# Hop 2 of a graph layer with the hi and lo halves of z as one 512-column product

## The chip, the cores and the metric

The kernel runs on one core of a Trainium2 chip. Its engines are TensorE (PE: matmuls; PEld: the loads of their stationary operand), VectorE (DVE), ScalarE (ACT), GpSimd (POOL) and the DMA queues, issued here by SyncE (SP). Each engine works through its own list of instructions in order and waits on semaphores. The metric is the device time of one execution in microseconds; before the change it is 675.03, the median of three runs.

## The reference, cut to what matters

Eight batches of 1024 nodes with 256 features go through two graph layers with layer norms. The first layer, written out here without batch index, is where the change lies:

```python
alpha = A * exp(leaky_relu(sj[None, :] + si[:, None] + ab))
transition = alpha / (alpha.sum(-1, keepdims=True) + 1e-12)
H, Xk = 0, x
for k in range(3):
    H = H + Xk @ Wk[k] + bk[k]
    Xk = transition @ Xk
x1 = layernorm(x + relu(H))
```

The second layer forms q, k and v from x1, sums `(q k^T / 8) * adj` over each row, takes a softmax of these sums over the nodes, multiplies v by it, and a second layer norm follows: `layernorm(x1 + w * v)`.

## The kernel before

The first layer is evaluated from the inside: with unnormalised weights a = alpha up to a row factor, y = x Wk[2], z = x Wk[1] + transition y (**hop 1**), and H = x Wk[0] + biases + transition z (**hop 2**). Each fp32 operand of a product is split into two fp32r halves, hi (rounded) and lo (the rest), and a product is the sum of three: hi hi, hi lo, lo hi. `mm3` (L1051) issues these three matmuls, L1053 to L1055.

A batch is cut into 8 tiles of 128 rows. Hop 2 of one tile (`hop2_tile`, L1142) is 8 steps over `jt`, each one `mm3` of 256 columns into the bank `hop[it % 2]` of 512 columns, of which it uses the left half. `z_cat[:, jt, :]` holds z_hi in columns 0 to 255 and z_lo in 256 to 511, side by side. The two banks alternate: tile `it` waits for `h_done` of tile `it - 2` (L1145). DVE empties a tile with one instruction, `xw = hop * rinv + xw` (L985), which raises `h_done`.

Batches overlap in slots. In slot s, the front half works on batch f = s (its y, its alpha weights), the back half on batch g = s - 1 (hop 1, hop 2, the second layer), and the tail on batch g - 1. There are slots 0 to 9; slots 2 to 7 are one loop. Hop 2 of batches 0 to 6 runs in slots 1 to 7, where a front half exists (`front` is true); that of batch 7 runs in slot 8 without one. On PE a slot with both halves is hop 1, the `xw2` products, hop 2, and then a hand-written sequence: transposes of x1 in blocks (`x1_transpose`), the `xw10` products of the next batch, the q and k products (`qk_half`), the scores and the v tiles.

The order on each engine is written out by hand. For DVE in this stretch:

- The **alpha units** (`alpha_unit`, L807, instruction L813) form 16 blocks of 128 x 512 weights of the next batch, `m_unit`. Each then goes through ACT (`a_hi_unit`, L584, a cast) and POOL (`a_lo_unit`, L417, the rest). The table `M_AT_HOP2` (L151) says which units stand behind which tile of hop 2: 0, 2, 2, 2, 2, 2, 1, 1; the last four, `range(12, UNITS)` (L1016), stand after hop 2.
- Behind each tile come the statistics of the tile before (`x1_stats`, L928), which need ACT's relu (L695) and POOL's residual add (L511). Behind tile 4 also the moments of the first four tiles.
- After hop 2: the lo part of the transposed block 0 (`x1t_lo_part`, L828; ACT has made the hi part in L628), statistics and moments (L850), block 1, four normalisations (`normalise_x1`, L821, which wait for POOL's `norm_scale`), the four alpha units, then the lo parts of q and k of the first half (`qk_lo_part(g, front, 0)`, L835 and L838), and later the scores.

PE's `xw10` of tile 6 (L1156; its wait is in L1160) writes the bank `misc`, the one from which `qk_lo_part(.., 0)` reads, and so waits for `qk_lo_done`.

Of the kernel before, what the change touches and what calls it, by code (L numbers as in the profile page):

```python
# [9 lines left out]
ALU = mybir.AluOpType  # L10
# [8 lines left out]
def bass_gnn_pair(nc, xT, x, adj, adjT, vecs, Wv0T, Wk2, Wk10, bk, WqkT, WvT, out):  # L19
# [13 lines left out]
    B, N, D = x.shape  # L33
    NT = N // P
# [7 lines left out]
    UNITS = NH * NT  # L42
# [9 lines left out]
    with ExitStack() as ctx:  # L52
        def sb(name, shape, dt=F32):
            return ctx.enter_context(nc.sbuf_tensor(name, shape, dt))

        def psum(name, shape):
            return ctx.enter_context(nc.psum_tensor(name, shape, F32))

        def sem(name):
            return ctx.enter_context(nc.semaphore(name))  # L60


        a_hi = sb("a_hi", [P, NT, N], F32R)
        a_lo = sb("a_lo", [P, NT, N], F32R)
# [5 lines left out]
        z_cat = sb("z_cat", [P, NT, 2 * D], F32R)  # L70
        xw = sb("xw", [P, NT, 2 * D])
# [20 lines left out]
        rinv = sb("rinv", [P, NT, 2])  # L92
# [25 lines left out]
        hop = [psum(f"hop{i}", [P, 512]) for i in range(2)]  # L118
# [29 lines left out]

        LO_AT_HOP2 = ((), (), (), (), (0, 1), (2,), (3,), (4,))
        M_AT_FIRST = ((0, 1), (2, 3), (4, 5), (6, 7), (8, 9), (10, 11), (12,), (13,))  # L150
        M_AT_HOP2 = ((), (0, 1), (2, 3), (4, 5), (6, 7), (8, 9), (10,), (11,))  # L151
        XW_AT_FIRST = (0, 1, 2, 4, 6, 8, 9, 10)
        LO_LEFT = sum(len(us) for us in LO_AT_HOP2)

# [67 lines left out]
        z_done = sem("z_done")  # L222
        y_lo_done = sem("y_lo_done")
        h_done = sem("h_done")
        stats_done = sem("stats_done")
        aggr_done = sem("aggr_done")
        var_done = sem("var_done")
# [28 lines left out]
        def nth(batch, per_batch, c):  # L256

            return batch * per_batch + c
# [491 lines left out]
        def _(dve):  # L750
            V = nc.vector
# [18 lines left out]
            for a in range(2):  # L770
                last = V.tensor_tensor(c_prod[:, a * DC:(a + 1) * DC], vec_cols[:, a:2 * DC:2],
                                       vec_cols[:, 2 * DC:3 * DC], ALU.mult)
# [7 lines left out]
            for k, (a, coef) in enumerate(zip(U_OF, COEF)):  # L780
                if a is not None:
                    last = V.tensor_scalar(w2_hi[:, :, D + k], u_psum[:, :, a], coef, None, ALU.mult)
            step(last)
            for k, (a, coef) in enumerate(zip(U_OF, COEF)):
                if a is not None:
                    last = V.scalar_tensor_tensor(w2_lo[:, :, D + k], u_psum[:, :, a], coef,
                                                  w2_hi[:, :, D + k].bitcast(F32), ALU.mult, ALU.subtract)
            last.then_inc(s_w2_ready, 1)
            dve.wait_ge(c_done, 1)
            for k in (0, 1, 5):  # L790
                last = V.tensor_scalar(c_add[:, k:k + 1], c_psum, COEF[k], None, ALU.mult)
# [24 lines left out]
            def normalise_x1(g, front, n):  # L816
                if n == TPH:
                    dve.wait_ge(shift_done, nth(g, 2, 2))
                elif n == NT - 2:
                    dve.wait_ge(shift_done, nth(g, 2, 2 if front else 3))  # L820
                V.tensor_scalar(xn[:, n, :], xn[:, n, :], rstd[:, n:n + 1], shift[:, n:n + 1],  # L821
                                ALU.mult, ALU.add).then_inc(x1_dve, 1)

            def x1t_lo_part(g, front, i):
                cols = slice(256 * i, 256 * i + 256)
                dve.wait_ge(x1t_hi_done, nth(g, 4, i + 1))
                hi, lo = x1t(front)
                V.tensor_tensor(lo[:, :, cols], x1t_bank(front, i)[:, :].rearrange("p (c n) -> p c n", c=DC),  # L828
                                hi[:, :, cols].bitcast(F32), ALU.subtract).then_inc(x1t_lo_done, 1)
# [60 lines left out]
            def pair_moments(g, i):  # L890

                pair = slice(2 * i, 2 * i + 2)
                dve.wait_ge(stats_done, nth(g, NT, 2 * i + 2))
                V.memset(var_e[:, pair], EPS)
                for n in (2 * i, 2 * i + 1):
                    V.bn_aggr(mv[:, n, :], stats[:, n, :]).then_inc(aggr_done, 1)
                dve.wait_ge(aggr_done, nth(g, NT, 2 * i + 2))
                V.tensor_scalar(n_mean[:, pair], mv[:, pair, 0], -1.0, None, ALU.mult)
                V.tensor_tensor(var_e[:, pair], mv[:, pair, 1], var_e[:, pair], ALU.add).then_inc(var_done, 1)
# [32 lines left out]
            def slot(s, front, back, tail):  # L932
                f, g, t = s, s - 1, s - 2
# [39 lines left out]
                for it in range(NT):  # L973
                    if back:

                        if it == 0:
                            dve.wait_ge(bias_done, nth(g, NT, NT))
                        if not front and it == NT - 1:
                            pair_moments(g, 2)
                            x1t_lo_part(g, front, 0)  # L980
                            x1t_lo_part(g, front, 1)
                            normalise_x1(g, front, 4)
                            normalise_x1(g, front, 5)
                        dve.wait_ge(hop_done, nth(g, 2 * NT, NT + it + 1))
                        V.scalar_tensor_tensor(xw[:, it, D:2 * D], hop[it % 2][:, 0:D], rinv[:, it, 0:1],  # L985
                                               xw[:, it, D:2 * D], ALU.mult, ALU.add).then_inc(h_done, 1)
                        if it:
                            x1_stats(g, it - 1)
                        if it == 4:
                            dve.wait_ge(stats_done, nth(g, NT, TPH))  # L990
                            moments(g, 0, aggr_done, var_done)
                    if front:
                        for u in (M_AT_HOP2 if back else M_AT_FIRST)[it]:
                            alpha_unit(f, u)
# [15 lines left out]
                if front:  # L1010
                    dve.wait_ge(stats_done, nth(g, NT, NT))
                    moments(g, 1, aggr_done, var_done)
                    x1t_lo_part(g, front, 1)
                    for n in range(TPH, NT):
                        normalise_x1(g, front, n)
                    for u in range(12, UNITS):  # L1016
                        alpha_unit(f, u)
                    qk_lo_part(g, front, 0)
                    x1t_lo_part(g, front, 2)
                    x1t_lo_part(g, front, 3)  # L1020
                    score_unit(g, 0)
                    score_unit(g, 1)
                    qk_lo_part(g, front, 1)
                    for u in range(2, SU):
                        score_unit(g, u)
                else:
                    pair_moments(g, 3)
                    qk_lo_part(g, front, 0)
                    normalise_x1(g, front, 6)
                    normalise_x1(g, front, 7)  # L1030
                    x1t_lo_part(g, front, 2)
                    score_unit(g, 0)
                    x1t_lo_part(g, front, 3)
                    for u in range(1, TPH):
                        score_unit(g, u)
                    qk_lo_part(g, front, 1)
                    for u in range(TPH, SU):
                        score_unit(g, u)
# [9 lines left out]
        def _(pe):  # L1048
            mm = nc.tensor.matmul

            def mm3(o, l_hi, l_lo, r_hi, r_lo, first, last):  # L1051

                mm(o, l_hi, r_hi, start=first, stop=False)  # L1053
                mm(o, l_hi, r_lo, start=False, stop=False)  # L1054
                return mm(o, l_lo, r_hi, start=False, stop=last)  # L1055
# [10 lines left out]
            for c in range(DC):  # L1066
                for k in range(DC):
                    last = mm(u_psum[:, c, :], wv0_T[:, k, c * P:(c + 1) * P], vec_cols[:, 2 * k:2 * k + 2],
                              start=(k == 0), stop=(k == DC - 1))
# [69 lines left out]
                    last = mm(o[:, 0:YL], a_lo[:, jt, rows], y_cat[:, jt, 0:YL], start=False, stop=(jt == NT - 1))  # L1139
                last.then_inc(hop_done, 1)  # L1140

            def hop2_tile(g, it):  # L1142

                if it >= 2:
                    pe.wait_ge(h_done, nth(g, NT, it - 1))  # L1145
                else:
                    pe.wait_ge(z_done, nth(g, NT, NT + it - 1))
                o, rows = hop[it % 2], slice(it * P, (it + 1) * P)
                for jt in range(NT):
                    if it == 0:  # L1150
                        pe.wait_ge(z_lo_done, nth(g, NT, jt + 1))
                    last = mm3(o[:, 0:D], a_hi[:, jt, rows], a_lo[:, jt, rows], z_cat[:, jt, 0:D],
                               z_cat[:, jt, D:2 * D], jt == 0, jt == NT - 1)
                last.then_inc(hop_done, 1)

            def xw10(f, back, nt):  # L1156
# [97 lines left out]
            def slot(s, front, back, tail):  # L1254
                f, g, t = s, s - 1, s - 2
# [30 lines left out]
                if back:  # L1286
                    for it in range(NT):
                        if not front and it == NT - 1:
                            x1_transpose(g, front, 0)
                            x1_transpose(g, front, 1)  # L1290
                        hop2_tile(g, it)
                        if front and it == 0:
                            si_four_rows(f, 1)

# [87 lines left out]
```

## Time and profile before

| | us |
|---|---|
| median of 3 runs (lowest, highest) | 675.03 (674.66, 675.31) |
| the profiled execution | 674.38 |
| its span, first to last instruction | 672.6 |
| PE busy | 655.1 (97%) |
| DVE busy | 440.3 (65%) |
| POOL busy | 389.7 (58%) |
| ACT busy | 353.4 (53%) |

Times in the trace count from the start of the span. A matmul's duration in the trace includes its way through the array, and neighbours overlap, so what a matmul costs in a run of them is the distance from one start to the next, not its listed duration. The rows come from slot 3 (batch 2 in the back half) unless another time is shown.

### The profile page before, as it was taken

How to read it: one execution, taken by the hardware profiler on the slowest of the kernel's cores; microseconds unless marked ns; L12 is line 12 of the kernel's file. 1: busy time of each engine (PE TensorE's matmuls, PEld its weight loads, DVE VectorE, ACT ScalarE, POOL GpSimd, SP SyncE). 2: the span in 40 equal slices, each digit the busy share in tenths (PEclk: the TensorE clock that was granted, in tenths of full speed). 3: DMA queues.
4: the chain of work that ended last, by engine and by line, in shares of the span. 5: the costliest groups of instructions: out<-in, count | busy, mean ns of one | idle time of the engine just before them, and what ended most of it. 6: DMA issues, size and time to landing. Idle time of an engine off the chain costs nothing.

```text
span 672.6 us, 14813 instructions
## 1 busy us (share of the span) xinstructions
PE 655.1 (97%) x4778; PEld 621.1 (92%) x4778; DVE 440.3 (65%) x1355; ACT 353.4 (53%) x858; POOL 389.7 (58%) x443
## 2 busy tenths in 40 slices
PE   8999999999999999999999999999999999999991
PEld 8899989999899988999899998999989999899980
DVE  5726775768747677466765676666775767746476
ACT  6914683347735385364752648425683347714243
POOL 5995778417863388534875267842778417834303
PEclk9999999999999999999999999999999999999996
DMA  8535517255361734537153561625617254322231
GB/s 311 174 94 184 194 57 257 65 180 167 110 204 62 229 114 129 183 93 264 49 183 129 156 234 47 215 85 184 202 53 253 69 166 177 113 75 94 96 118 70
DMA packets 63354, 98.16 MB, mean 146 GB/s; under 512 B 5672, under 2 KB 25824, under 8 KB 63328
## 3 DMA queue, kind: packets, MB, share of 16 engines
q1 hardware_dynamic: 62912, 97.57, 44.5%
q8 instruction: 14, 0.23, 0.1%
q10 hardware_dynamic: 416, 0.27, 0.1%
q14 instruction: 12, 0.10, 0.0%
HBM read 89.39 MB, written 8.42 MB: 145 GB/s over the span
## 4 chain that ended last, share of the span: by engine, by line
PE 95%; ACT 2%; DVE 1%; issue 1%; DMA 0%; POOL 0%; DVEq 0%
PE hop L1053 9%; PE hop L1055 9%; PE hop L1054 9%; PE hop L1138 9%; PE hop L1137 9%; PE hop L1139 8%; PE gen L1053 8%; PE gen L1055 8%; PE gen L1054 8%; PE misc L1053 2%; PE misc L1055 2%; PE misc L1054 2%; PE si_b L1251 2%; PE si_b L1252 2%; PE hop L1251 2%; PE hop L1252 2%
## 5 line engine op out<-in xcount | busy, mean ns | idle before, releaser
L423 POOL TENSOR_TENSOR a_lo<-m_unit,a_hi 128x512 fp32r<-128x512 f32 x128 | 164.0, 1300 | 32.1 <-ACT a_hi L589 21.0
L1053 PE MATMUL hop<-z_cat,a_hi 128*128 128x256 f32 x512 | 144.8, 283 | 0.0
L1055 PE MATMUL hop<-z_cat,a_lo 128*128 128x256 f32 x512 | 144.1, 281 | 0.0
L1054 PE MATMUL hop<-z_cat,a_hi 128*128 128x256 f32 x512 | 144.1, 281 | 0.0
L1138 PE MATMUL hop<-y_cat,a_hi 128*128 128x258 f32 x480 | 136.0, 283 | 0.0
L1137 PE MATMUL hop<-y_cat,a_hi 128*128 128x258 f32 x480 | 135.8, 283 | 0.0
L1139 PE MATMUL hop<-y_cat,a_lo 128*128 128x258 f32 x480 | 134.3, 280 | 0.0
L511 POOL TENSOR_TENSOR xn<-xw,xn 128x256 f32<-128x256 f32 x64 | 47.3, 739 | 93.2 <-ACT xw L695 93.2
L1054 PEld LDWEIGHTS hop<-z_cat,a_hi 128*128 128x128 f32 x512 | 96.4, 188 | 0.0
L1055 PEld LDWEIGHTS hop<-z_cat,a_lo 128*128 128x128 f32 x512 | 96.4, 188 | 0.0
L1053 PEld LDWEIGHTS hop<-z_cat,a_hi 128*128 128x128 f32 x512 | 96.4, 188 | 0.0
L1139 PEld LDWEIGHTS hop<-y_cat,a_lo 128*128 128x128 f32 x480 | 91.4, 190 | 0.0
L1138 PEld LDWEIGHTS hop<-y_cat,a_hi 128*128 128x128 f32 x480 | 90.6, 189 | 0.0
L1137 PEld LDWEIGHTS hop<-y_cat,a_hi 128*128 128x128 f32 x480 | 90.1, 188 | 0.0
L813 DVE SCALAR_TENSOR_TENSOR m_unit<-si_b,factor,m_unit 128x512 f32<-128x512 f32 x128 | 88.8, 738 | 0.9 <-DMA m_unit<-adjT_dram 0.9
L491 POOL TENSOR_TENSOR z_cat<-xw,z_cat 128x256 fp32r<-128x256 f32 x64 | 46.6, 738 | 71.9 <-ACT z_cat L663 70.9
L663 ACT CAST z_cat<-xw 128x256 fp32r<-128x256 f32 x64 | 25.9, 408 | 115.9 <-DVE xw L916 115.9
L589 ACT CAST a_hi<-m_unit 128x512 fp32r<-128x512 f32 x128 | 79.4, 635 | 1.3 <-DVE m_unit L813 1.1
L695 ACT ACTIVATE xw<-xw 128x256 f32<-128x256 f32 x64 | 26.7, 417 | 89.8 <-DVE xw L985 89.8
L985 DVE SCALAR_TENSOR_TENSOR xw<-hop,rinv,xw 128x256 f32<-128x256 f32 x64 | 30.9, 482 | 65.0 <-PE hop L1055 64.9
L1053 PE MATMUL gen<-w_hi,xt_hi 128*128 128x512 f32 (+1 forms) x208 | 73.4, 353 | 0.0
L1055 PE MATMUL gen<-w_hi,xt_lo 128*128 128x512 f32 (+1 forms) x208 | 71.3, 343 | 0.0
(191 smaller groups left out, 1523.7 us busy)
## 6 DMA issues: line engine op xcount, KB each, us to landing
m_unit<-adjT_dram SPq DMA_DIRECT2D x128, 256.0 KB, 4.6
stage<-adj_dram SPq DMA_DIRECT2D x128, 256.0 KB, 4.2
stage<-xT_dram SPq DMA_DIRECT2D x32, 256.0 KB, 3.8
xn<-x_dram SPq DMA_DIRECT2D x16, 512.0 KB, 5.1
out_dram<-v_sb SPq DMA_DIRECT2D x14, 512.0 KB, 3.2
xw<-si_dram SPq DMA_DIRECT2D x14, 256.0 KB, 3.5
out_dram<-v_sb SPq DMA_DIRECT2D x3, 256.0 KB, 2.1
xw<-Wk_dram SPq DMA_DIRECT2D x1, 512.0 KB, 5.6
```

The source lines that it names most:

```text
L423: TT(a_lo[:, jt, cols], m_unit[:, u % MR, :], a_hi[:, jt, cols].bitcast(F32), ALU.subtract)\
L491: TT(z_cat[:, it, D:2 * D], xw[:, it, 0:D], z_cat[:, it, 0:D].bitcast(F32), ALU.subtract)\
L511: TT(xn[:, it, :], xw[:, it, D:2 * D], xn[:, it, :], ALU.add).then_inc(res_done, 1)
L589: nc.scalar.copy(a_hi[:, jt, h * HALF:(h + 1) * HALF], m_unit[:, u % MR, :]).then_inc(a_hi_act, 1)
L813: V.scalar_tensor_tensor(m_unit[:, u % MR, :], si_b[h][:, :], factor[:, jt, 0:1], m_unit[:, u % MR, :], ALU.max, ALU.mult).then_inc(m_done, 1)
L985: V.scalar_tensor_tensor(xw[:, it, D:2 * D], hop[it % 2][:, 0:D], rinv[:, it, 0:1], xw[:, it, D:2 * D], ALU.mult, ALU.add).then_inc(h_done, 1)
L1053: mm(o, l_hi, r_hi, start=first, stop=False)
L1054: mm(o, l_hi, r_lo, start=False, stop=False)
L1055: return mm(o, l_lo, r_hi, start=False, stop=last)
L1137: mm(o[:, 0:YL], a_hi[:, jt, rows], y_cat[:, jt, 0:YL], start=(jt == 0), stop=False)
L1138: mm(o[:, 0:YL], a_hi[:, jt, rows], y_cat[:, jt, YL:2 * YL], start=False, stop=False)
L1139: last = mm(o[:, 0:YL], a_lo[:, jt, rows], y_cat[:, jt, 0:YL], start=False, stop=(jt == NT - 1))
```

## The change

In hop 2 of batches 0 to 6 a step now issues two matmuls: a_hi times the whole 512 columns of `z_cat` (z_hi beside z_lo), and a_lo times z_hi into the left half. The left half of the bank then holds hi hi + lo hi, the right half hi lo. DVE adds the right half first (a new instruction, which raises the new semaphore `h_half`), waits for it, and then adds the left half as before. The alpha units behind the tiles become 0, 2, 1, 2, 1, 2, 1, 1, and six instead of four stand after hop 2. Hop 2 of batch 7 keeps the old form.

```diff
-        M_AT_HOP2 = ((), (0, 1), (2, 3), (4, 5), (6, 7), (8, 9), (10,), (11,))
+        M_AT_HOP2 = ((), (0, 1), (2,), (3, 4), (5,), (6, 7), (8,), (9,))
...
                         dve.wait_ge(hop_done, nth(g, 2 * NT, NT + it + 1))
+                        if front:
+                            V.scalar_tensor_tensor(xw[:, it, D:2 * D], hop[it % 2][:, D:2 * D], rinv[:, it, 0:1],
+                                                   xw[:, it, D:2 * D], ALU.mult, ALU.add).then_inc(h_half, 1)
+                            dve.wait_ge(h_half, nth(g, NT, it + 1))
                         V.scalar_tensor_tensor(xw[:, it, D:2 * D], hop[it % 2][:, 0:D], rinv[:, it, 0:1],
                                                xw[:, it, D:2 * D], ALU.mult, ALU.add).then_inc(h_done, 1)
...
-                    for u in range(12, UNITS):
+                    for u in range(10, UNITS):
                         alpha_unit(f, u)
...
-            def hop2_tile(g, it):
+            def hop2_tile(g, front, it):
...
-                    last = mm3(o[:, 0:D], a_hi[:, jt, rows], a_lo[:, jt, rows], z_cat[:, jt, 0:D],
-                               z_cat[:, jt, D:2 * D], jt == 0, jt == NT - 1)
+                    if front:
+                        mm(o[:, :], a_hi[:, jt, rows], z_cat[:, jt, :], start=(jt == 0), stop=False)
+                        last = mm(o[:, 0:D], a_lo[:, jt, rows], z_cat[:, jt, 0:D], start=False, stop=(jt == NT - 1))
+                    else:
+                        last = mm3(o[:, 0:D], a_hi[:, jt, rows], a_lo[:, jt, rows], z_cat[:, jt, 0:D],
+                                   z_cat[:, jt, D:2 * D], jt == 0, jt == NT - 1)
```

On DVE, behind tiles 3 and 4 of hop 2 (`xw<-hop` empties a tile, `m_unit` is an alpha unit, BN_STATS to `var_e` are statistics and moments), before:

```order
L985 SCALAR_TENSOR_TENSOR xw<-hop,rinv,xw 128x256
L930 BN_STATS stats<-xn 128x6
L813 SCALAR_TENSOR_TENSOR m_unit<-si_b,factor,m_unit 128x512 x2
L984 REGISTER_ALU
L985 SCALAR_TENSOR_TENSOR xw<-hop,rinv,xw 128x256
L930 BN_STATS stats<-xn 128x6
L853 MEMSET var_e 128x4
L855 BN_AGGR mv<-stats 128x2 x4
L857 TENSOR_SCALAR n_mean<-mv 128x4
L858 TENSOR_TENSOR var_e<-mv,var_e 128x4
L813 SCALAR_TENSOR_TENSOR m_unit<-si_b,factor,m_unit 128x512 x2
```

and the same place now:

```order
L987 SCALAR_TENSOR_TENSOR xw<-hop,rinv,xw 128x256
L990 SCALAR_TENSOR_TENSOR xw<-hop,rinv,xw 128x256
L931 BN_STATS stats<-xn 128x6
L814 SCALAR_TENSOR_TENSOR m_unit<-si_b,factor,m_unit 128x512 x2
L985 REGISTER_ALU
L987 SCALAR_TENSOR_TENSOR xw<-hop,rinv,xw 128x256
L990 SCALAR_TENSOR_TENSOR xw<-hop,rinv,xw 128x256
L931 BN_STATS stats<-xn 128x6
L854 MEMSET var_e 128x4
L856 BN_AGGR mv<-stats 128x2 x4
L858 TENSOR_SCALAR n_mean<-mv 128x4
L859 TENSOR_TENSOR var_e<-mv,var_e 128x4
```

Each tile has two emptying instructions, and behind tile 4's moments one alpha unit follows instead of two.

On DVE after hop 2, from the second transposed block (`z_cat<-hop`) through the normalisations (`xn`) and alpha units to the split of q and k (`q_lo`, `k_cat`), before:

```order
L828 TENSOR_TENSOR z_cat<-hop,z_cat 128x2x256
L821 TENSOR_SCALAR xn<-xn,rstd,shift 128x256 x4
L813 SCALAR_TENSOR_TENSOR m_unit<-si_b,factor,m_unit 128x512 x4
L835 TENSOR_TENSOR q_lo<-misc,q_hi 64x512
L838 TENSOR_TENSOR k_cat<-misc,k_cat 64x512
```

and now (the first batch's slot in both cases):

```order
L829 TENSOR_TENSOR z_cat<-hop,z_cat 128x2x256
L819 ISA
L822 TENSOR_SCALAR xn<-xn,rstd,shift 128x256 x4
L814 SCALAR_TENSOR_TENSOR m_unit<-si_b,factor,m_unit 128x512 x6
L836 TENSOR_TENSOR q_lo<-misc,q_hi 64x512
L839 TENSOR_TENSOR k_cat<-misc,k_cat 64x512
```

Six alpha units instead of four stand between the normalisations and the split of q and k; the rest of the order is unchanged.

## Rows read from the trace of the kernel before

**Rows 1.** The page: busy us (share) xinstructions; chain that ended last, by engine.

```profile
PE 655.1 (97%) x4778; PEld 621.1 (92%) x4778; DVE 440.3 (65%) x1355; ACT 353.4 (53%) x858; POOL 389.7 (58%) x443
...
PE 95%; ACT 2%; DVE 1%; issue 1%; DMA 0%; POOL 0%; DVEq 0%
```

**Rows 2.** Waits of PE, whole span: line, releaser: us in total, times, longest.

```profile
PE misc L1272 <- DVE w_max L1043: 2.1, 1, 2.1
...
PE misc L1053 <- DVE xt_lo L828: 0.2, 1, 0.2
```

**Rows 3.** One hop 2: us, PE, PEld, DVE, ACT, POOL, PEclk, DMA; PE's timeline.

```profile
217.45:240.51 23.06, 23.06 (x197) 23.06 (x196) 14.54 (x35) 11.28 (x27) 10.22 (x14) 1.00 0.71 227
...
221.13 0.28 PE L1053 MATMUL hop<-z_cat,a_hi 128*128 128x256 f32 x1
...
239.64 0.28 PE L1053 MATMUL hop<-z_cat,a_hi 128*128 128x256 f32 x1
```

**Rows 4.** Timeline of PE after hop 2: transposes, `xw10`, scores, v.

```profile
242.17 0.60 PE L1186 MATMUL hop<-ident,xn 128*128 128x128 f32 x4
...
246.74 0.39 PE L1053 MATMUL gen<-w_hi,xt_hi 128*128 128x512 f32 x1
...
250.61 0.39 PE L1055 MATMUL gen<-w_hi,xt_lo 128*128 128x512 f32 x1
...
259.13 0.39 PE L1251 MATMUL si_b<-k_cat,q_hi 128*128 128x512 f32 x1
...
259.84 0.39 PE L1252 MATMUL si_b<-k_cat,q_lo 128*128 128x512 f32 x1
260.06 0.28 PE L1053 MATMUL gen<-wv_hi,z_cat 128*128 128x256 f32 x1
...
260.77 0.40 PE L1251 MATMUL hop<-k_cat,q_hi 128*128 128x512 f32 x1
```

**Rows 5.** Timeline of DVE in hop 1, row sum and its reciprocal.

```profile
197.15 0.22 DVE L904 SCALAR_TENSOR_TENSOR rsum<-hop,factor 128x2 f32<-128x2 f32 x1 [1.64 <-PE hop L1139]
197.40 0.17 DVE L909 RECIPROCAL rinv<-rsum 128x2 f32<-128x2 f32 x1
```

**Rows 6.** Timeline of DVE in hop 2, emptying of tile 3 (idle before, releaser).

```profile
229.16 0.48 DVE L985 SCALAR_TENSOR_TENSOR xw<-hop,rinv,xw 128x256 f32<-128x256 f32 x1 [0.73 <-PE hop L1055]
```

**Rows 7.** Timeline of DVE after hop 2.

```profile
240.55 0.48 DVE L985 SCALAR_TENSOR_TENSOR xw<-hop,rinv,xw 128x256 f32<-128x256 f32 x1 [0.84 <-PE hop L1055]
...
242.51 0.69 DVE L828 TENSOR_TENSOR z_cat<-hop,z_cat 128x512 fp32r<-128x512 f32 x1 [0.50 <-ACT z_cat L628]
...
245.63 1.39 DVE L821 TENSOR_SCALAR xn<-xn,rstd,shift 128x256 f32<-128x256 f32 x4 [0.78 <-POOL shift L441]
246.94 2.72 DVE L813 SCALAR_TENSOR_TENSOR m_unit<-si_b,factor,m_unit 128x512 f32<-128x512 f32 x4
249.57 0.67 DVE L835 TENSOR_TENSOR q_lo<-misc,q_hi 64x512 fp32r<-64x512 f32 x1
250.27 0.69 DVE L838 TENSOR_TENSOR k_cat<-misc,k_cat 64x512 fp32r<-64x512 f32 x1
```

**Rows 8.** Weight load of `xw10` tile 6; the same and the k split in slot 7.

```profile
251.60 0.19 PEld L1053 LDWEIGHTS misc<-w_hi,xt_hi 128*128 128x128 f32 x1
...
573.12 0.69 DVE L838 TENSOR_TENSOR k_cat<-misc,k_cat 64x512 fp32r<-64x512 f32 x1
...
574.46 0.19 PEld L1053 LDWEIGHTS misc<-w_hi,xt_hi 128*128 128x128 f32 x1
```

**Rows 9.** Timeline of ACT after hop 2: relu of tile 7, copy of block 0.

```profile
241.07 0.42 ACT L695 ACTIVATE xw<-xw 128x256 f32<-128x256 f32 x1 [1.92 <-DVE xw L985]
...
241.90 0.58 ACT L628 CAST z_cat<-hop 128x512 fp32r<-128x512 f32 x1
```

**Rows 10.** Timeline in the last batch: a DVE release and PE's weight load.

```profile
645.42 0.69 DVE L828 TENSOR_TENSOR xt_lo<-gen,xt_hi 128x512 fp32r<-128x512 f32 x1
...
646.16 0.19 PEld L1053 LDWEIGHTS misc<-xt_hi,wqk_hi 128*128 128x128 f32 x1 [0.59 <-DVE xt_lo L828]
```

More of the change, by code:

```diff
@@ L224, in bass_gnn_pair @@
         h_done = sem("h_done")
+        h_half = sem("h_half")
         stats_done = sem("stats_done")
@@ L1290, in slot @@
                             x1_transpose(g, front, 1)
-                        hop2_tile(g, it)
+                        hop2_tile(g, front, it)
                         if front and it == 0:
```

## The prediction

> **What bounds the kernel now.** I read the page first: TensorE (PE) is busy 655.1 of 672.6 us and the chain that ended last runs on PE for 95% of the span [rows 1]. Then the waits of PE alone: six entries, one time each, from 2.1 us down to 0.2, on lines that belong to the start or the last batch [rows 2]. So between them PE never waits: every slot is a sequence of matmuls at full clock (the window of one hop 2 has PEclk 1.00, the upper of its two levels, 2.4 GHz) [rows 3]. What the kernel gains is PE time saved in a slot, and what it loses is any wait put into one. The slots repeat: the same instruction (first weight load of `xw10` of tile 6) starts at 251.60 and 574.46, four slots of 80.72 us apart [rows 8]. I work out one slot and multiply by seven, since hop 2 runs seven times with the new code (batches 0 to 6).
>
> **The change part by part.** *Matmuls, on the path.* Before, a step (one `jt`) is three products of 256 columns. From 221.13 to 239.64 there are 52 steps: 18.51 / 52 = 0.356 us a step, 0.1186 a product [rows 3]. At 2.4 GHz 256 columns are 0.1067, so a product costs some 0.012 beyond its columns. Now a step is one product of 512 and one of 256. The trace has no such step, but it has both widths. 512 columns: `xw10` of tiles 3 to 5 is 18 products from 246.74, the last at 250.61, so 3.87 / 17 = 0.2276; four score products from 259.13 to 260.06 give 0.2325; a score product followed by a 256-column one takes 0.22 (259.84 to 260.06). 256 columns: six from 260.06 to 260.77 give 0.118 [rows 4]. A new step is thus 0.2276 + 0.118 = 0.346, with ends of 0.34 (0.22 + 0.12) and 0.3505 (0.2325 + 0.118). I take 0.346, the long unbroken run. Saved: 0.0099 x 64 steps = 0.63 us a slot, **4.4 us** in seven (2.4 to 7.1).
>
> The trace shows 0.0119 us beyond the columns for each narrow product. The Trainium skill ("TensorE: Matmul & The Clock Gate", section "Back-to-back issue gap") puts the isolated gap at columns over 2.4 GHz plus about 2.5 ns. By it a step would fall from 327.5 to 325.0 ns, an estimate of 1.1 us saved in all, and the time would be about 682.6. The rows disagree with its level (356 against 327.5).
>
> *The second emptying step, on VectorE (DVE).* `h_done` of a tile now comes after two instructions of 0.48, the second waiting for the first's own signal. How long a DVE instruction that waits for its predecessor lags is seen at the row sum and its reciprocal: ends 197.37, next begins 197.40, so 0.03 [rows 5]. Price: 0.51 us later for each `h_done`. Inside hop 2 this is covered: PE needs `h_done` of a tile only two tiles on, one whole tile (8 x 0.346 = 2.77) after its product ended, and it comes after 0.04 + 0.99. DVE's own load of a two-unit tile was the period, 8 x 0.356 = 2.85, minus 0.73 idle: 2.12 [rows 6]; plus 0.4 to 0.5 for the extra step it is 2.6, under 2.77. The new spread puts one unit on tile 4, which also has the moments. The transposes of the second block wait for tile 7's `h_done` too, at 242.17 [rows 4]; it would come at 241.54, 0.6 early. So the cover holds, at a cost of zero; without it the tile period would become DVE's.
>
> The trace shows that an instruction without a wait starts 0.09 before its predecessor ends (four alpha units, 246.94 + 2.72 against 249.57) [rows 7], and one with a wait 0.03 after it. The Trainium skill ("VectorE: DVE Perf Modes", section "The DRAIN you can't avoid") says that a semaphore between chained instructions costs nothing extra. By it the step would cost 0.39 and the forecast be 0.8 us lower; here the rows say 0.12 each.
>
> *After hop 2 the cover is thin.* Tile 7's product ends at 240.51. The DVE then empties it (240.55), does an alpha unit, splits the first transposed block (242.51), forms the moments, normalises (245.63, released by POOL's shift), does the alpha units (246.94) and splits q and k (249.57, 250.27), ending at 250.96 [rows 7]. PE has `xw10` of tile 6 next in its queue, which waits for exactly that (`qk_lo_done`, same bank `misc`), and loads its weights at 251.60: **slack 0.64 us**. In the last such slot it is 573.81 against 574.46, 0.65 [rows 8].
>
> Two things push the end of this chain. First, the late `h_done`: ACT's relu of tile 7 begins at 241.07, right behind it, after 1.92 us of idleness, and ACT's copy of the transposed block (241.90) stands behind the relu and one cast [rows 9]. The DVE's split at 242.51 waited 0.50 for that copy [rows 7], so it moves by the full 0.51, the moments and POOL's shift with it. Secondly, six alpha units stand ahead of `qk_lo_part(0)` instead of four: (249.57 - 246.94) / 4 = 0.66 each, so 1.32. The two moved units leave hop 2, where DVE was idle anyway, so they give nothing back. Together 1.83; minus the slack 0.64, plus 0.05 from DVE's end to the weight load, as in the last batch (645.42 + 0.69 = 646.11, load at 646.16) [rows 10]: a PE wait of 1.24 us a slot, **8.7 us** in seven. Behind the waiting `xw10(6)` stand the scores, `qk_half(1)` and all V tiles; nothing there has idle PE time to give back, so the wait is a loss in full. The alpha units 10 and 11 are needed later by ACT (its `a_hi` 10 stands behind the copies of blocks 2 and 3), so they cost no one else.
>
> Sum: 672.6 of span + 8.7 - 4.4 = 676.9, with the 1.8 outside the span 678.7 against 674.38. The median of the runs shown is 0.65 above the profiled one, so I forecast **679.3**. With the step's ends (gain 7.1 or 2.4) it is 676.6 to 681.3.
>
> **The rivals.** *A, the emptying is absorbed:* the 0.50 that DVE idled before 242.51 swallows the extra step, if ACT's copy doesn't move. Then only the alpha units count: 1.32 - 0.64 + 0.05 = 0.73, 5.1 in seven, net +0.7: 675.7. Against it: the copy stands behind the relu on ACT. *B, faster:* a wide product costs its columns alone and the narrow one behind it is loaded in its shadow, so that a step is 768 columns at 2.4 GHz, 0.320. Saved 0.036 x 448 = 16.1, net -7.4: 667.6. It decides for faster from a step below 0.356 - 8.7 / 448 = 0.3365. Against it: the runs of both widths lie over their columns, by 0.011 (0.118 against 0.1067) and 0.014 (0.2276 against 0.2133). *C, the wide product saves next to nothing:* 512 columns run like the score products or worse, a step of 0.3505 to 0.356, gain 0 to 2.4: 681.3 to 683.7, middle 682.5. For it: the score's weights alternate as a_hi and a_lo do. This is also the side on which the rule of the skill's TensorE page lies. *D, hop 2 becomes DVE's:* if alpha units ran slower beside the two emptyings, by over 0.1 us each, the two-unit tiles would run past 2.77 and, once the lag is over 1.7 us, PE would wait there as well; a few tenths a slot more, about 684. The one-unit tiles in between, with 0.8 us to spare, speak against it.
>
> **How the numbers follow.** Forecast (676.6 to 681.3) 0.63; A 0.12; B 0.07; C 0.13; D 0.05. A measurement of this kernel tells some 0.2%, 1.35 us, from no change: same is 673.7 to 676.4. Faster is B and a corner of A, 0.09; same is most of A and the low edge of the forecast, 0.13; slower the rest, 0.78. The range 674.5 to 683.5 takes in the forecast, A and nearly all of C, and leaves out B, D and edges, somewhat under 0.2.
>
> **What would show it.** In the profile after: steps of 512 + 256 in hop 2 with starts 0.346 apart (0.34 to 0.3505 keeps the forecast; 0.32 is B); no PE wait inside hop 2 (else D); a new entry in PE's waits, `xw10` on `misc` released by DVE's k_cat, seven times, 1.2 us each (0.7 is A); the k_cat split ending 12.3 us after hop 2's last product instead of 10.45. I am wrong if that entry is missing or under 0.5 us a slot, or if a step falls below 0.3365.

## The result and the profile after

The changed kernel takes 681.91 us (680.55 to 682.07, five runs) against 674.93 (674.42 to 675.31, five runs): ratio 1.0096, interval 1.0085 to 1.0107, so 5.7 to 7.2 us slower. The forecast was 679.3 in 674.5 to 683.5. The profiled execution took 680.55 with a span of 678.8, 6.2 above the span before.

The page first, busy time and the chain that ended last, as in [rows 1]:

```profile
PE 655.8 (97%) x4330; PEld 598.7 (88%) x4330; DVE 467.9 (69%) x1411; ACT 353.5 (52%) x858; POOL 389.6 (57%) x443
...
PE 83%; DVE 11%; ACT 3%; POOL 2%; issue 2%; ACTq 0%; POOLq 0%; DVEq 0%
```

PE has 448 instructions fewer (7 x 64), yet the chain now leaves PE for 17% of the span, most of it on DVE. PE's busy time even grows a little, 655.1 to 655.8: part of the stalls that follow lies within the listed duration of the product before them and counts as busy. Where the time goes the waits tell; of PE (line, releaser, us in total, times, longest), against [rows 2]:

```profile
PE misc L1058 <- DVE k_cat L839: 5.5, 7, 0.8
PE misc L1281 <- DVE w_max L1048: 2.1, 1, 2.1
```

and of the weight loads:

```profile
PEld misc L1058 <- DVE k_cat L839: 7.2, 7, 1.1
...
PEld misc L1058 <- DVE z_cat L829: 1.9, 6, 0.3
```

The new entry at the head is the forecast one: `xw10` of tile 6 on bank `misc`, released by DVE's k split (`k_cat`, the lo part of k), seven times. The view counts only the time after the last product's listed end, so the 0.8 isn't the loss, which is worked out below. A second entry, loads on `misc` released by the split of a transposed block (`z_cat`), six times 0.3, was not in the forecast: it is the first q and k product.

One hop 2 by stretch, as in [rows 3] (us; PE, PEld, DVE, ACT, POOL busy; PEclk; DMA):

```profile
218.97:241.69 22.72, 22.72 (x133) 19.95 (x132) 16.91 (x40) 11.30 (x27) 9.72 (x13) 1.00 0.69 229
```

and its steps by PE's timeline:

```profile
225.73 0.39 PE L1158 MATMUL hop<-z_cat,a_hi 128*128 128x512 f32 x1
225.96 0.28 PE L1159 MATMUL hop<-z_cat,a_lo 128*128 128x256 f32 x1
...
240.48 0.39 PE L1158 MATMUL hop<-z_cat,a_hi 128*128 128x512 f32 x1
```

Hop 2 is 22.72 us instead of 23.06: the change saves 0.34 a slot. From 225.73 to 240.48 are 42 steps, 14.75 / 42 = 0.351; the wide product has 0.23 of it, the narrow one 0.12. The waits of PE have no entry inside hop 2.

Behind hop 2 (last product ends 241.69), DVE, answering [rows 6] in its first row (it comes after a tile with two units: 0.16 idle now instead of 0.73) and [rows 7] in the others:

```profile
227.69 0.48 DVE L987 SCALAR_TENSOR_TENSOR xw<-hop,rinv,xw 128x256 f32<-128x256 f32 x1 [0.16 <-PE hop L1159]
...
241.73 0.48 DVE L987 SCALAR_TENSOR_TENSOR xw<-hop,rinv,xw 128x256 f32<-128x256 f32 x1 [0.28 <-PE hop L1159]
242.25 0.48 DVE L990 SCALAR_TENSOR_TENSOR xw<-hop,rinv,xw 128x256 f32<-128x256 f32 x1
...
244.21 0.69 DVE L829 TENSOR_TENSOR z_cat<-hop,z_cat 128x512 fp32r<-128x512 f32 x1 [0.49 <-ACT z_cat L629]
...
247.34 1.38 DVE L822 TENSOR_SCALAR xn<-xn,rstd,shift 128x256 f32<-128x256 f32 x4 [0.79 <-POOL shift L442]
248.63 4.04 DVE L814 SCALAR_TENSOR_TENSOR m_unit<-si_b,factor,m_unit 128x512 f32<-128x512 f32 x6
252.59 0.67 DVE L836 TENSOR_TENSOR q_lo<-misc,q_hi 64x512 fp32r<-64x512 f32 x1
253.29 0.69 DVE L839 TENSOR_TENSOR k_cat<-misc,k_cat 64x512 fp32r<-64x512 f32 x1
```

ACT's relu of tile 7 and its copy of block 0, as in [rows 9]:

```profile
242.77 0.42 ACT L696 ACTIVATE xw<-xw 128x256 f32<-128x256 f32 x1 [1.70 <-DVE xw L990]
...
243.60 0.58 ACT L629 CAST z_cat<-hop 128x512 fp32r<-128x512 f32 x1
```

and PE's loads, as in [rows 8], with the first product of the next hop 2:

```profile
246.60 0.19 PEld L1058 LDWEIGHTS misc<-z_cat,wqk_hi 128*128 128x128 f32 x1 [0.32 <-DVE z_cat L829]
...
254.04 0.19 PEld L1058 LDWEIGHTS misc<-w_hi,xt_hi 128*128 128x128 f32 x1 [1.05 <-DVE k_cat L839]
...
300.62 0.39 PE L1158 MATMUL hop<-z_cat,a_hi 128*128 128x512 f32 x1
```

The split ends at 253.98, 12.29 us after hop 2; before it was 10.45. The weight load follows 0.06 later, 12.35 after hop 2 instead of 11.09: 1.26 us lost a slot. The first products of hop 2 in slots 3 and 4 start at 218.97 and 300.62: a slot of 81.65 where it was 80.71 (217.45 to 298.16), that is +1.26 - 0.34 with 0.02 left over. From slot 1's hop 2 to slot 8's it is 6.5 us in all, 0.93 a slot. The span grew by 6.2, because slot 1's hop 2, before which nothing was changed, began 0.33 earlier in this execution (55.69 against 56.02).

### The profile page after: what moved, and what is told of

Same layout as the page of the kernel before. It is cut to its first block, busy times and chain, and to the rows that moved or that the text cites. A ratio compares the mean times of both kernels' runs of the same rounds, so it can differ in the third digit from the quotient of the medians.

```text
span 678.8 us, 13973 instructions
## 1 busy us (share of the span) xinstructions
PE 655.8 (97%) x4330; PEld 598.7 (88%) x4330; DVE 467.9 (69%) x1411; ACT 353.5 (52%) x858; POOL 389.6 (57%) x443
## 4 chain that ended last, share of the span: by engine, by line
PE 83%; DVE 11%; ACT 3%; POOL 2%; issue 2%; ACTq 0%; POOLq 0%; DVEq 0%
PE hop L1158 15%; PE hop L1143 9%; PE hop L1142 8%; PE hop L1144 8%; PE hop L1159 8%; PE gen L1058 5%; PE gen L1060 5%; PE gen L1059 5%; DVE m_unit L814 4%; PE si_b L1260 2%; PE si_b L1261 2%; PE misc L1058 2%; PE hop L1260 2%; PE hop L1261 2%; PE misc L1060 2%; PE misc L1059 2%
## 5 line engine op out<-in xcount | busy, mean ns | idle before, releaser
L1158 PE MATMUL hop<-z_cat,a_hi 128*128 128x512 f32 x448 | 158.2, 395 | 0.0
L1159 PE MATMUL hop<-z_cat,a_lo 128*128 128x256 f32 x448 | 126.6, 283 | 0.0
L1158 PEld LDWEIGHTS hop<-z_cat,a_hi 128*128 128x128 f32 x448 | 84.1, 188 | 18.8
L1159 PEld LDWEIGHTS hop<-z_cat,a_lo 128*128 128x128 f32 x448 | 84.2, 188 | 0.0
L1059 PE MATMUL gen<-w_lo,xt_hi 128*128 128x512 f32 (+1 forms) x208 | 71.1, 342 | 0.0
L905 DVE SCALAR_TENSOR_TENSOR rsum<-hop,factor 128x2 f32<-128x2 f32 x64 | 14.0, 220 | 79.9 <-PE hop L1144 71.3
L847 DVE SCALAR_TENSOR_TENSOR stage<-si_b,stage 128x512 f32<-128x512 f32 x64 | 42.3, 689 | 20.1 <-PE si_b L1261 20.1
```

Source lines behind the costliest of these rows:

```text
L1158: mm(o[:, :], a_hi[:, jt, rows], z_cat[:, jt, :], start=(jt == 0), stop=False)
L1159: last = mm(o[:, 0:D], a_lo[:, jt, rows], z_cat[:, jt, 0:D], start=False, stop=(jt == NT - 1))
```

## The experiments

The theory was the sum of the prediction: a gain per step, and a loss where a chain on DVE outgrows a slack of 0.64 us. The rivals to be told apart: that one of the two additions (the second emptying step, the two units moved) does it alone; that DVE's load in hop 2 or its total is what counts, not its order. "Slot" in the table is the distance between the first products of hop 2 in slots 3 and 4; "split" is the end of the k split, counted from the end of hop 2; ratios are to the kernel before, timed again beside each kernel. Slots and splits are read from one execution each.

| kernel | product | emptying | late units | slot | split | ratio (95%) |
|---|---|---|---|---|---|---|
| before | narrow | 1 step | 4 | 80.71 | 10.46 | |
| changed | wide | 2 | 6 | 81.65 | 12.29 | 1.0096 (1.0085 to 1.0107) |
| `wide_old_spread` | wide | 2 | 4 | 80.56 | 10.98 | 0.9986 (0.9977 to 0.9995) |
| `narrow_new_spread` | narrow | 1 | 6 | 81.46 | 11.78 | 1.0080 (1.0066 to 1.0094) |
| `narrow_two_steps` | narrow | 2 | 6 | 82.01 | 12.29 | 1.0126 (1.0111 to 1.0142) |
| `two_steps_old_spread` | narrow | 2 | 4 | 80.93 | 10.98 | 1.0022 (1.0013 to 1.0031) |
| `wide_split_early` | wide | 2 | 6, 2 behind the split | 80.58 | 10.97 | 0.9986 (0.9976 to 0.9996) |
| `five_later` | wide | 2 | 5 | 81.25 | 11.91 | 1.0064 (1.0050 to 1.0077) |
| `five_later_tile6_light` | wide | 2 | 5 | 81.01 | 11.63 | 1.0034 (1.0022 to 1.0046) |
| `wide_act_copy_first` | wide | 2 | 4 | 80.42 | 10.64 | 0.9965 (0.9952 to 0.9979) |

**The old spread with the wide product.**

```diff
-        M_AT_HOP2 = ((), (0, 1), (2,), (3, 4), (5,), (6, 7), (8,), (9,))
+        M_AT_HOP2 = ((), (0, 1), (2, 3), (4, 5), (6, 7), (8, 9), (10,), (11,))
...
-                    for u in range(10, UNITS):
+                    for u in range(12, UNITS):
```

> The wide product and the emptying in two steps stay, the alpha units are spread as in the kernel before (twelve behind the tiles of hop 2, four later). Theory (the six late alpha units carry the loss): the DVE chain behind hop 2 is late by the emptying alone, 0.5 us, under the 0.64 of slack at xw10 of tile 6, so PE's wait there is gone in all seven slots; the gain of the wide product, 7 x 0.34 = 2.4, stays; the short wait at the first q and k product, seen in the changed kernel with some 0.18 us a slot, stays too (1.3). About 1.1 below the kernel before, 673.8. Rival (DVE can't carry twelve units and two emptyings in hop 2): two-unit tiles take 2.6 and tile 4 with its moments some 3.2 against a period of 2.82, PE waits for h_done inside hop 2, and the time is not below the kernel before.

674.27 us against 675.21: the loss is gone and 0.9 are won. Its DVE at the end of hop 2 (end of the last product 240.23), and PE's loads for the first q and k product (245.14) and for `xw10` of tile 6 (251.48):

```profile
239.31 0.73 DVE L814 SCALAR_TENSOR_TENSOR m_unit<-si_b,factor,m_unit 128x512 f32<-128x512 f32 x1
240.26 0.48 DVE L987 SCALAR_TENSOR_TENSOR xw<-hop,rinv,xw 128x256 f32<-128x256 f32 x1 [0.22 <-PE hop L1159]
...
245.14 0.19 PEld L1058 LDWEIGHTS misc<-z_cat,wqk_hi 128*128 128x128 f32 x1 [0.32 <-DVE z_cat L829]
...
247.17 2.73 DVE L814 SCALAR_TENSOR_TENSOR m_unit<-si_b,factor,m_unit 128x512 f32<-128x512 f32 x4
249.80 0.67 DVE L836 TENSOR_TENSOR q_lo<-misc,q_hi 64x512 fp32r<-64x512 f32 x1
250.51 0.70 DVE L839 TENSOR_TENSOR k_cat<-misc,k_cat 64x512 fp32r<-64x512 f32 x1
...
251.48 0.19 PEld L1058 LDWEIGHTS misc<-w_hi,xt_hi 128*128 128x128 f32 x1
```

The split ends at 251.21, 0.27 before the load: no wait there. DVE reaches tile 7 with 0.22 to spare, so it carries twelve units beside two emptyings each, and the new spread wasn't needed for hop 2. The margin is thin: in slot 6 of the same execution ACT's copy of `si_b` waited for a transfer until 474.91, 15.7 us into hop 2 where slot 3 has 14.4. The delay passed by the relu to POOL's residual add and on to DVE, which emptied tile 7 0.32 late, and that slot took 80.85:

```profile
474.91 0.59 ACT L583 COPY si_b<-xw 128x512 f32<-128x512 f32 x1 [2.73 <-DMA xw<-si_dram]
...
481.25 0.43 DVE L931 BATCH_NORM_STATS2 stats<-xn 128x6 f32<-128x256 f32 x1 [0.91 <-POOL xn L512]
```

The wait at the first q and k product (245.14) stays, and eats part of the 0.34.

**The new spread alone.** The same two lines, the other way round, in the kernel before.

> The kernel before with the new spread of the alpha units alone (ten behind the tiles, six later); three narrow products and one emptying as before. Theory: the two units, 2 x 0.66 = 1.32, less the slack of 0.64, plus 0.05 give a PE wait of 0.73 us a slot at xw10 of tile 6, 5.1 in seven: 680.0. Rival (the emptying in two steps is what delays PE): no wait, 675.0 within 0.5.

680.69 against 675.21, with one emptying step and narrow products. In its trace, slot 3 (hop 2 ends at 242.56):

```profile
248.98 4.04 DVE L813 SCALAR_TENSOR_TENSOR m_unit<-si_b,factor,m_unit 128x512 f32<-128x512 f32 x6
253.64 0.69 DVE L838 TENSOR_TENSOR k_cat<-misc,k_cat 64x512 fp32r<-64x512 f32 x1
...
254.39 0.19 PEld L1053 LDWEIGHTS misc<-w_hi,xt_hi 128*128 128x128 f32 x1 [0.70 <-DVE k_cat L838]
```

So moving two units is the larger part of the loss, by itself 0.75 a slot, 5.3 in seven and 5.5 in the runs, against 5.1 expected.

**The split earlier in DVE's list.** The changed kernel with

```diff
-                    for u in range(10, UNITS):
+                    for u in range(10, 14):
                         alpha_unit(f, u)
                     qk_lo_part(g, front, 0)
+                    for u in range(14, UNITS):
+                        alpha_unit(f, u)
```

> The changed kernel, with its ten and six alpha units, but the split of q and k stands behind the fourth of the six late units and not behind the sixth. Theory (the place of the split in DVE's list carries the loss, not DVE's load): the split ends 10.97 us after hop 2 instead of 12.29, PE loads the weights of xw10 of tile 6 at 11.1, the wait there is gone: the same as with the old spread, 673.8. Rival (the two moved units are missing somewhere else too, so the wait moves to the first score, which needs all sixteen): PE waits at the first score instead, by up to 0.7 us a slot, 678 to 679.

674.31: the same as with the old spread, with DVE's load as in the changed kernel. The last two units stand behind the split and end at 252.15. The first score starts at 252.51 without a wait, and of the new waits only the short one at the first q and k product is left (six times, 2.1 us of weight-load idle in all):

```profile
250.02 0.69 DVE L839 TENSOR_TENSOR k_cat<-misc,k_cat 64x512 fp32r<-64x512 f32 x1
250.74 1.41 DVE L814 SCALAR_TENSOR_TENSOR m_unit<-si_b,factor,m_unit 128x512 f32<-128x512 f32 x2
```

So the order costs, not the amount of work.

**Three narrow products with everything else as changed.**

```diff
-                        mm(o[:, :], a_hi[:, jt, rows], z_cat[:, jt, :], start=(jt == 0), stop=False)
+                        mm(o[:, 0:D], a_hi[:, jt, rows], z_cat[:, jt, 0:D], start=(jt == 0), stop=False)
+                        mm(o[:, D:2 * D], a_hi[:, jt, rows], z_cat[:, jt, D:2 * D], start=False, stop=False)
```

> The changed kernel with its emptying in two steps and its spread, but three products of 256 columns a step: a_hi times z_hi into the left half, a_hi times z_lo into the right half, a_lo times z_hi into the left half. Only the width differs from the changed kernel. Theory (one product fewer is worth 0.0035 to 0.004 us a step): 7 x 64 steps give back 1.6 to 2.4, so 683.5 to 684.3. Rival (the width itself does nothing or costs): 681.9 or less.

683.88, a ratio 0.0030 above the changed kernel's, 2.0 us; by the traces 82.01 against 81.65 a slot, 0.36 or 2.5 in seven. The wide product is a gain, at the small end of what I had given it.

**The emptying in two steps alone.** The same three products in the kernel with the old spread.

> Three products of 256 columns as in the kernel before, but the a_hi times z_lo product goes to the right half of the bank, so that DVE empties in two steps; the alpha units are spread as in the kernel before. Only the emptying differs from the kernel before. Theory: PE doesn't wait inside hop 2 and not at xw10 of tile 6, only at the first q and k product, 0.16 to 0.18 us a slot: 1.2 above the kernel before, 676.4. Rival (the emptying is wholly covered, or, on the other side, DVE can't carry it with twelve units): 675.2, or over 678 with waits for h_done in hop 2.

676.60 against 674.97. Its weight loads wait on `misc` for the split of a block, and no longer for the k split:

```profile
PEld misc L1058 <- DVE z_cat L829: 2.0, 6, 0.3
```

Hop 2 is 23.06 as before, so DVE's second step is covered there, and the slot is 0.22 longer: 0.18 of it lies at the first q and k product, whose second matmul starts 5.25 us after hop 2 (ends at 241.66) and not 5.07 (240.51), first in this kernel, then in the one before:

```profile
246.91 0.39 PE L1059 MATMUL misc<-z_cat,wqk_hi 128*128 128x512 f32 x1
```

```profile
245.58 0.39 PE L1054 MATMUL misc<-z_cat,wqk_hi 128*128 128x512 f32 x1
```

The four corners show that the two additions don't add up simply. With narrow products the slot is 80.71 before, +0.22 with two steps, +0.75 with six late units, and +1.30 with both, more than the sum of 0.97. Alone, the 0.52 of the second step hides in the slack at `xw10` of tile 6, and only the q and k product waits. Behind six late units, which have used up that slack, it counts in full: 0.75 + 0.52 is 1.27, 0.03 short of what was measured.

**Five late units.** Eleven units behind the tiles as 0, 2, 1, 2, 1, 2, 2, 1 and five later.

> The changed kernel with eleven alpha units behind the tiles of hop 2 and five later. Theory (each late unit adds 0.66 us to the chain that ends at the split of q and k): the split ends 11.63 us after hop 2, PE waits 0.6 us a slot: slot 0.25 to 0.3 longer than before, 677. Rival (a threshold, not a sum: any unit too many costs the same): 681.9 as with six, or 674.3 as with four.

679.36, neither the expected 677 nor a threshold. The split ended 0.28 later than the sum said. DVE in its slot 3 (hop 2 ends at 241.93):

```profile
239.68 0.48 DVE L990 SCALAR_TENSOR_TENSOR xw<-hop,rinv,xw 128x256 f32<-128x256 f32 x1
240.60 0.43 DVE L931 BATCH_NORM_STATS2 stats<-xn 128x6 f32<-128x256 f32 x1 [0.44 <-POOL xn L512]
240.95 1.39 DVE L814 SCALAR_TENSOR_TENSOR m_unit<-si_b,factor,m_unit 128x512 f32<-128x512 f32 x2
242.26 0.47 DVE L987 SCALAR_TENSOR_TENSOR xw<-hop,rinv,xw 128x256 f32<-128x256 f32 x1
```

The statistics behind tile 6 wait 0.44 for POOL, and two units follow, so tile 7 is emptied from 242.26 and not from 241.97. To test that, tile 6 was made light (shown against `five_later`):

```diff
-        M_AT_HOP2 = ((), (0, 1), (2,), (3, 4), (5,), (6, 7), (8, 9), (10,))
+        M_AT_HOP2 = ((), (0, 1), (2, 3), (4, 5), (6,), (7, 8), (9,), (10,))
```

> As five_later, with the eleven early alpha units as 0, 2, 2, 2, 1, 2, 1, 1 behind the tiles, so that tile 6 has one unit and not two. Theory (in five_later the DVE reached tile 7 about 0.28 us late because tile 6, which also waits 0.44 for POOL's residual add, had two units; the chain behind hop 2 took that over): tile 7 is emptied at once, the split of q and k ends 11.63 us after hop 2 and not 11.90, PE's wait is 0.6 us, the slot 80.96: 676.7 to 677.0. Rival (the fifth late unit costs more than its 0.66 by itself): 679.4 as in five_later.

677.22 against 674.83, 0.2 above the range expected. Tile 7 is emptied 0.04 after hop 2 (241.38), and the split ends at 253.01, 11.63 after it:

```profile
241.42 0.48 DVE L987 SCALAR_TENSOR_TENSOR xw<-hop,rinv,xw 128x256 f32<-128x256 f32 x1 [0.29 <-PE hop L1159]
...
252.32 0.69 DVE L839 TENSOR_TENSOR k_cat<-misc,k_cat 64x512 fp32r<-64x512 f32 x1
```

So each late unit adds its 0.66 (10.98, 11.63, 12.29), and a late start at tile 7 adds itself. Both of these executions also have the late transfer in slot 6, with DVE's wait for POOL at 1.14 and 1.13: the slot took 81.95 and 81.34, so seven slots came to more than seven times slot 3.

**ACT's copy ahead of the relu.** The rest of the loss, at the q and k product, was laid to the late relu. On ACT, with the old spread and the wide product:

```diff
                 for it in range(NT):
+                    if front and it == NT - 1:
+                        x1t_hi_copy(g, front, 0)
                     act.wait_ge(h_done, nth(g, NT, it + 1))
...
                 if front:
-                    x1t_hi_copy(g, front, 0)
                     a_hi_unit(f, g, back, 5)
```

> The wide product with the old spread of the alpha units, and on ACT the copy of the first transposed block stands ahead of the relu of tile 7 instead of behind it and a cast. Theory (the rest of the loss is the late relu, which delays ACT's copy, DVE's splits and so the first q and k product by 0.18 us a slot): ACT copies while DVE empties tile 7 in two steps, the second product of qk_half(0) starts 5.07 us after hop 2 as in the kernel before and not 5.25, and the slot keeps the whole 0.34 of the wide product: 2.4 below the kernel before, 672.8, below both kernels. Rival (the wait at the q and k product comes from DVE's longer emptying itself, which ACT's order can't change): as with the old spread alone, 674.3.

672.67 (672.52 to 673.11) against 674.97: faster than both kernels, by 0.35% and 1.3%. ACT in slot 3 (hop 2 ends at 239.56), and PE's load for the q and k product:

```profile
240.03 0.59 ACT L629 CAST z_cat<-hop 128x512 fp32r<-128x512 f32 x1 [0.43 <-PE hop L1196]
240.63 0.42 ACT L698 ACTIVATE xw<-xw 128x256 f32<-128x256 f32 x1
...
244.19 0.19 PEld L1059 LDWEIGHTS misc<-z_cat,wqk_hi 128*128 128x128 f32 x1
```

The copy fills the time in which DVE empties tile 7, the load at 244.19 has no wait, and PE has only the six waits of the kernel before left. The slot is 80.42, shorter than before by 0.29 of the 0.34; where the other 0.05 goes was not followed.

**Why the wide product doesn't cost 0.2276.** Three kernels with one execution each, all with the wide product and the old spread. In the changed kernel the mean distance from the start of a wide product to the next start was 0.2305, mostly 0.224 or 0.234, and 0.1203 for the narrow one. This leaves out seven wide products, one a slot, that stand behind a short product with `ident` and take 0.316; with them the mean is 0.2318, the 0.232 of the expectations. The first kernel multiplies a_hi by other columns, so that hop 2's a_hi z is left out:

```diff
+                        mm(o[:, :], a_hi[:, jt, rows], w10_hi[:, jt % DC, :], start=(jt == 0), stop=False)
```

> The wide product with the old spread, in which a_hi is multiplied by 512 columns of the weights w10_hi in place of z_cat: hop 2's result is wrong, the lengths of all operands are the same. It asks why a 512-column product takes 0.232 us in hop 2 and 0.2276 in the xw10 run. If the moving operand decides it, the distance from the wide to the narrow product falls to 0.227; if the changing weights or the narrow product behind it decide, it stays at 0.232. The time is about that of the kernel with the old spread in either case, 672 to 675.

0.2328 (0.2341 with the seven), nearly all from 0.230 to 0.234, the 0.224 gone; 673.98 us. The second takes other weights, and leaves out a_hi z as well:

```diff
+                        mm(o[:, :], xt_hi[:, jt % DC, rows], z_cat[:, jt, :], start=(jt == 0), stop=False)
```

> The kernel with the wide product and the old spread, in which z_cat is multiplied by blocks of xt_hi in place of a_hi (other numbers, same lengths). If the tensor that the stationary weights come from decides the price, the distance from wide to narrow falls to 0.227, the price in the xw10 run, whose weights are xt_hi and xt_lo; otherwise it stays at 0.232 or more. Total about 674 in either case.

0.2305 and 0.1204, the same as in the changed kernel; 674.40 us. The third leaves out the narrow product, a_lo z_hi:

```diff
-                        mm(o[:, :], a_hi[:, jt, rows], z_cat[:, jt, :], start=(jt == 0), stop=False)
-                        last = mm(o[:, 0:D], a_lo[:, jt, rows], z_cat[:, jt, 0:D], start=False, stop=(jt == NT - 1))
+                        last = mm(o[:, :], a_hi[:, jt, rows], z_cat[:, jt, :], start=(jt == 0), stop=(jt == NT - 1))
```

> The kernel with the wide product and the old spread, with the narrow product a_lo times z_hi left out, so that hop 2 is eight wide products a tile, with new stationary weights each. It asks whether the narrow neighbour makes the wide product dearer. If it does, the distance from wide to wide is 0.227 as in the xw10 run; if not, 0.232 or more. The hop 2 is shorter than DVE's work for it, so PE waits for h_done there and the total says little: 655 to 675.

Five weight loads, one for each wide product, take 1.12 us, so (1.12 - 0.19) / 4 = 0.2325 from one to the next, by the timeline; the mean of all that follow each other without a wait is 0.2325 too:

```profile
225.99 1.12 PEld L1158 LDWEIGHTS hop<-z_cat,a_hi 128*128 128x128 f32 x5
```

PE waits for DVE in hop 2 here (666.36 us): eight such products take 1.86, and DVE was busy for 2.65 of a two-unit tile in the changed kernel (2.81 less 0.16). From the waits of PE:

```profile
PE hop L1158 <- DVE xw L990: 18.5, 24, 1.7
```

With xt_hi as weights the step is seen in PE's timeline: 229.62 to 230.67 is three steps, 0.35 each, as in the changed kernel.

```profile
229.62 0.39 PE L1158 MATMUL hop<-z_cat,xt_hi 128*128 128x512 f32 x1
229.84 0.28 PE L1159 MATMUL hop<-z_cat,a_lo 128*128 128x256 f32 x1
...
230.67 0.39 PE L1158 MATMUL hop<-z_cat,xt_hi 128*128 128x512 f32 x1
```

None of the three brought the 0.2276 of the `xw10` run: neither the moving operand, nor the tensor of the weights, nor the narrow neighbour alone decides it. Nor is 0.2276 fixed: in the changed kernel the same 18 products of `xw10` take 0.2269 to 0.2296 each, by slot. What sets the price stays open.

## Why the prediction was right, and where its sizes were off

- **What bounds the kernel.** As read: PE had no idle time to give back, and what was put in as a wait came out as time. The slack of 0.64 us in [rows 7, 8] was the number on which the sign hung.
- **The chain after hop 2.** Forecast: the split ends 12.3 us after hop 2; measured 12.29. Its two terms were shown apart: 0.51 for the emptying (10.98 against 10.46, 0.52), 1.32 for two units (11.78, 1.32). The wait of 1.24 a slot was 1.26, 8.8 us in seven against 8.7.
- **The gain of the wide product.** The term of the sum that was mis-sized. I took 0.2276 + 0.118 from the long `xw10` run for a step of 0.346, and 4.4 us. It measured 0.351, 0.2305 for the wide product and 0.1203 for the narrow one, so both parts were taken too low, by 0.003 and 0.002. Hop 2 shortened by 0.34 us a slot, 2.4 in seven, the lower end of the bounds. With that the sum is 8.8 - 2.4 = 6.4, against a measured span of +6.2 and runs of +5.7 to +7.2. The step lies just past the sign that was to keep the forecast (0.34 to 0.3505), and step and median (681.91) lie just inside rival C (0.3505 to 0.356, 681.3 to 683.7), to which I gave 0.13. The wide product itself lies between the two rows that I had, 0.2276 and the score products' 0.2325 [rows 4]. Of the 2.6 us by which the forecast was too low, 1.9 lie in the span; the other 0.7 came in because the median lies 1.36 above the profiled execution and not 0.65.
- **Rival A** (the emptying absorbed) fell: DVE again idled 0.49 for ACT's copy, which began at 243.60, 1.91 after hop 2 and not 1.39, and with ACT's copy moved ahead of the relu the split ended at 10.64 and not 10.98. **Rival B** (0.320 a step) fell by the step of 0.351. **Rival D** fell: no wait for `h_done` in hop 2, even with twelve units.
- **A second wait was put at nothing.** The prediction priced the late relu at `xw10` of tile 6 alone. The first q and k product has a slack of its own that I didn't look up, and the late relu overran it by 0.18. In the changed kernel this costs nothing extra, since PE would have spent it at `xw10` of tile 6; with the old spread it is most of what keeps the wide product from its 0.34.
- **The cover in hop 2** held, and was thinner than reckoned at one place that I didn't price: tile 6, behind which the statistics wait for POOL. One unit there is hidden, two delayed tile 7 by 0.29; in slot 6 of `wide_old_spread`, where POOL was later still, one was enough for that.

## What to carry to other kernels

When an engine never waits, look for the waits that it almost has: the end of each chain that releases it, against the time at which it arrives. A change that makes the bound engine faster and adds a little to such a chain is judged by that slack, and what one addition uses up of it, the next pays in full. If the work must be added, the order on the other engines is what pays: here the same instructions cost +6.5 us or gave -2.3, by the place of two alpha units and one copy.

## What the runs showed of the hardware

A product of 512 columns in fp32r doesn't have one price at full clock. At a granted clock of 1.00 its distance to the next was 0.2269 to 0.2296 in a run of 18 in the changed kernel, by slot, and 0.2305 in hop 2 of the same kernel, there in two levels of 0.224 and 0.234 in a repeating order. Changing the weights' tensor left the two levels; with another moving operand only the upper was left, and without the narrow neighbour most lie from 0.228 to 0.233. An instruction of DVE that waits for its predecessor's own semaphore starts 0.04 after that one ends (241.73 + 0.48 = 242.21, next 242.25), while one without a wait starts 0.08 before the end (242.25 + 0.48 = 242.73, next 242.65):

```profile
242.65 0.42 DVE L931 BATCH_NORM_STATS2 stats<-xn 128x6 f32<-128x256 f32 x1
```

So the extra emptying step cost DVE's queue 0.52 and not 0.40. The Trainium skill ("VectorE: DVE Perf Modes", section "The DRAIN you can't avoid") says that a semaphore between chained instructions costs nothing extra; these rows differ by 0.12.
